# Projecting the context of batches 1 to 3 in pieces between the slots of the preceding batch's cross-attention

### What is the reference?

```python
x = x + xattn(layernorm(x), ctx)      # 16 heads of 16
x = x + self_attn(layernorm(x))       # causal, rotary
x = x + moe_ffn(layernorm(x))         # 8 experts, the best 2 weighted

def xattn(query, ctx):
    q = heads(query @ Wq + bq); k = heads(ctx @ Wk + bk); v = heads(ctx @ Wv + bv)
    attn = softmax(clip(q @ k.T * 16 ** -0.5, -1e4, 1e4))
    return merge(attn @ v) @ Wo + bo
```

### What does the change do?

The two functions become one, `context_attention`. It projects batch 0 (blocks 0 to 7) first, and each later block in four pieces of three slots: keys of either half of the features, then values of either half of the block. The pieces stand between `values` and `scores` of a slot and use PSUM bank 7; maxima, scores, the turned maxima and the output share a ring of three pairs of banks. GpSimd splits the context and the keys of the later blocks, which ScalarE copies out of PSUM first. Features are ordered by lane, and the keys lie in DRAM as 48 rows a head (leading, low, leading), so one load brings them; the two rows for the maxima come first. The second key half of batch 0 is kept in buffers and stored after pair 1 has been asked for.

```diff
-        k_parts = dram("k_parts", (2, NH, DH, S), F32)
+        k_parts = dram("k_parts", (NH, 3 * DH, S), F32)
-        project_inputs(...)
-        cross_attention(...)
+        context_attention(...)
...
+    BUFS, UNITS, RING, XRING = 4, 16, 4, 3
+    FIRST = NBLK // B
+    PV_BANK, PROJ_BANK, FLAG_ROW, FLAG_AT = 6, 7, 96, 400
+    PIECES = {}
+    for n in range(FIRST, NBLK):
+        if n < 2 * FIRST:
+            first, step = -12 + 14 * (n - FIRST) + (10 if n > FIRST else 0), 3
+        else:
+            first, step = 114 + 16 * (n - 2 * FIRST), 4
+        PIECES[n] = tuple(first + step * k for k in range(4))
+    PIECE_SLOTS = 3
+    SLOTS = range(-12, PERIODS * UNITS)
...
+    KEYS_SLOT = {2: 4, 3: 20}
+    for p in range(4, PAIRS_ALL):
+        KEYS_SLOT[p] = 16 * p - 28
+    for b in range(1, B):
+        KEYS_SLOT[8 * b] = PIECES[FIRST * (b + 1) - 1][3] + 5
...
+    def bank(*unit):
+        return 2 * (PLACE[unit] % 3)
...
+            def load_keys(p):
+                b = p % BUFS
+                wait(sp, s["s_ready"], UNITS * (p - BUFS + 1))
+                for h in range(2):
+                    sp.dma_start(k_st[b][64 * h + 2:64 * h + QROWS, :].bitcast(F32), k_parts[2 * p + h]).then_inc(s_kq[b], 16)
+                    sp.dma_start(q_st[b][64 * h:64 * h + QROWS, :].bitcast(F32), q_parts[2 * p + h]).then_inc(s_kq[b], 16)
...
+            for n in range(FIRST):
+                load_context(n + XRING)
+                store_keys(n)
+                if n % 2:
+                    store_values(n // 2)
...
+            stored(FIRST, 4)
+            load_keys(0)
+            load_values(0)
...
+            store_late_keys()
+            for g, r, jj in slots():
+                if g in context_at:
+                    load_context(context_at[g])
+                if g in item_at:
+                    store_keys(item_at[g])
+                if g in values_at:
+                    store_values(values_at[g])
+                if g in keys_at:
+                    p = keys_at[g]
...
+                    if p % 8 == 0:
+                        stored(2 * FIRST * (p // 8) + FIRST, 4 * (p // 8 + 1))
+                    load_keys(p)
+                if g in load_values_at:
+                    load_values(load_values_at[g])
...
+            def split(n):
+                g_.wait_ge(s_ctx[n % XRING], 48 * (n // XRING + 1))
+                g_.wait_ge(c_["v"], 2 * (n - 1))
+                g_.tensor_copy(x_hi[:, n % 2], ctx_a[:, n % XRING]).then_inc(c_["y_hi"], 1)
+                g_.tensor_copy(x_twice[:, n % 2], ctx_b[:, n % XRING]).then_inc(c_["y_twice"], 1)
+                g_.wait_ge(c_["y_hi"], n - FIRST + 1)
+                low_part(n)
+                g_.wait_ge(c_["y_twice"], n - FIRST + 1)
+                g_.tensor_tensor(x_last[0:R2, n % 2], ctx_b[0:R2, n % XRING], x_twice[0:R2, n % 2].bitcast(F32), ALU.subtract
+                                 ).then_inc(c_["y_last"], 1)
+
+            def split_keys(t):
+                raw = k_raw[:, t % 2]
+                g_.wait_ge(c_["raw"], t - FIRST + 1)
+                g_.wait_ge(s_store[t % 2], 48 * (t // 2))
+                g_.tensor_copy(k_split[:, t % 2, 0, :], raw).then_inc(c_["hi"], 1)
+                g_.wait_ge(c_["hi"], t - FIRST + 1)
+                g_.tensor_tensor(k_split[:, t % 2, 1, :], raw, k_split[:, t % 2, 0, :].bitcast(F32), ALU.subtract
+                                 ).then_inc(c_["lo"], 1)
...
+            def later_block(g):
+                for n, starts in PIECES.items():
+                    for k, first in enumerate(starts):
+                        rel = g - first
+                        if not 0 <= rel < PIECE_SLOTS:
+                            continue
+                        if rel == 0 and k == 0:
+                            wait_split(pe, n)
+                            pe.wait_ge(c_["vals"], 2 * n)
+                        elif rel == 0 and k < 3:
+                            pe.wait_ge(c_["raw"], item(n, k - 1) - FIRST + 1)
+                        elif rel == 0:
+                            pe.wait_ge(c_["vals"], 2 * n + 1)
+                        if k < 2:
+                            keys_piece(n, k, psum[:, PROJ_BANK, :], range(2 * rel, min(2 * rel + 2, 5)))
+                        else:
+                            values_piece(n, k - 2, psum[:, PROJ_BANK, :], range(4 * rel, min(4 * rel + 4, 10)))
...
+                p, u = of_values(r, jj)
+                if real(p):
+                    values(p, u)
+                later_block(g)
+                p, u = of_scores(r, jj)
+                if real(p):
+                    scores(p, u)
```

More of the change, by code:

```diff
@@ L144, in norm_and_turn @@
     return dve, pe
[L147 to L227, removed]
@@ new lines, in context_attention, with slots, real @@
+        c_ = {n: sem("pc_" + n) for n in names}
+        names = ("load", "turned", "q", "full", "hi", "low", "store")
+        q_ = {n: sem("pq_" + n) for n in names}
+        s_stat, s_rstd = sem("ln1_stat"), sem("ln1_rstd")
+        norm_dve, norm_pe = norm_and_turn("ln1", psum, x_sb, ident, mv, rstd, xn, xnT, q_["turned"], sem)
+        block = life.enter_context(nc.Block())
+        def slots():
+            for g in SLOTS:
+                yield g, g // UNITS, g % UNITS
+        def real(p):
+            return 0 <= p < PAIRS_ALL
@@ L502, in _, with load_context @@
         @block.sync
         def _(sp):
-            def load(i, b):
-                p = BUFS * i + b
+            def load_context(n):
+                if n >= XRING:
+                    wait_split(sp, n - XRING)
+                cols = bass.ds((n % FIRST) * KB, KB)
+                sp.dma_start(ctx_a[:, n % XRING, :], a["ctxT"][n // FIRST, 0:P, cols]).then_inc(s_ctx[n % XRING], 16)
+                for half in range(2):
+                    sp.dma_start(ctx_b[half * R2:half * R2 + R2, n % XRING, :], a["ctxT"][n // FIRST, P:DC, cols]
+                                 ).then_inc(s_ctx[n % XRING], 16)
@@ new lines, in _, with store_keys @@
+            kd = k_parts.rearrange("(b c h) (g d) t -> b c g d h t", b=B, c=FC, g=3)
+            def store_keys(t):
+                if t < FIRST:
+                    n, c = t, 0
+                    sp.wait_ge(c_["lead_hi"], t + 1)
+                    sp.wait_ge(c_["lead_lo"], t + 1)
+                else:
+                    n, c = (t + FIRST) // 2, t % 2
+                    sp.wait_ge(c_["hi"], t - FIRST + 1)
+                    sp.wait_ge(c_["lo"], t - FIRST + 1)
+                for g, part in enumerate((0, 1, 0)):
+                    sp.dma_start(kd[n // FIRST, c, g, :, :, bass.ds((n % FIRST) * KB, KB)],
+                                 k_split[:, t % 2, part, :].bitcast(F32)).then_inc(s_store[t % 2], 16)
@@ L506, in load, with stored, ones_rows @@
+            def stored(keys, values):
+                for n in range(2):
+                    sp.wait_ge(s_store[n], 48 * (keys // 2))
+                    sp.wait_ge(s_vstore[n], 16 * (values // 2))
+            def ones_rows(b):
+                for h in range(2):
+                    sp.dma_start(k_st[b][64 * h:64 * h + 2, :].bitcast(F32), k_st[0][0:2, :].bitcast(F32)).then_inc(s_kq[b], 16)
+            def load_keys(p):
+                b = p % BUFS
                 wait(sp, s["s_ready"], UNITS * (p - BUFS + 1))
@@ L529, in _ @@
[L529 to L533 removed]
+            sp.dma_start(x_sb[:], a["x"].rearrange("(t p) d -> p t d", p=P)).then_inc(q_["load"], 16)
+            sp.dma_start(ident[:], a["ident"]).then_inc(q_["load"], 16)
+            for k, name in enumerate(("xk", "xv")):
+                sp.dma_start(w_a[:, k, :], a[name + "_w"][0:P]).then_inc(c_["w"], 16)
+                for half in range(2):
+                    sp.dma_start(w_b[half * R2:half * R2 + R2, k, :], a[name + "_w"][P:DC]).then_inc(c_["w"], 16)
+                    sp.dma_start(bias[R2 + half:R2 + half + 1, k, :], a[name + "_b"]).then_inc(c_["w"], 16)
@@ new lines, in _ @@
+            load_context(0)
+            sp.dma_start(wq, a["xq_w"].rearrange("(c p) n -> p c n", p=P)).then_inc(q_["load"], 16)
+            sp.dma_start(bq[:], a["xq_b"]).then_inc(q_["load"], 16)
+            load_context(1)
+            load_context(2)
+            sp.dma_start(pick[:], a["pick"]).then_inc(s["pick"], 16)
+            sp.wait_ge(c_["const"], 2)
+            sp.dma_start(q_parts[:, 0:2, :], q_zeros.rearrange("n (r t) -> n r t", r=2)).then_inc(q_["store"], 16)
+            for n in range(FIRST):
+                load_context(n + XRING)
+                store_keys(n)
+                if n % 2:
+                    store_values(n // 2)
+                if n == 1:
+                    sp.wait_ge(q_["hi"], 4)
+                    sp.wait_ge(q_["low"], 4)
+                    for first, part in ((2, 0), (2 + DH, 0), (2 + 2 * DH, 1)):
+                        for c in range(FC):
+                            for b in range(B):
```

(211 more changed lines are left out.)

550 lines of the change are left out of this document (231 added, 319 removed).

### What does the profiler show before the change?

One profiled execution on the slowest core, in us unless ns is written; L12 is line 12 of the kernel. 1 busy time (PEld: TensorE's weight loads), 2 busy tenths in 40 slices (PEclk: granted clock), 3 DMA queues, 4 the chain that ended last, 5 costly groups with the idle time before them and its releaser, 6 DMA issues. The chain is left out here.

```text
span 1597.8 us, 31670 instructions
## 1 busy us (share of the span) xinstructions
PE 1427.1 (89%) x12152; PEld 929.2 (58%) x12152; DVE 1135.2 (71%) x1787; ACT 787.2 (49%) x1017; POOL 90.4 (6%) x63
## 2 busy tenths in 40 slices
PE   6689853999999999999999999874988999999999
PEld 4678741444444444444444444432767899999998
DVE  7467646688889888988888898153757566655554
ACT  2233320577777777777777777511761122222221
POOL 2122124000000000000000000021000000000000
PEclk9899985699999999999999999976997999999999
DMA  4999999967667766776677660015312111011100
GB/s 121 296 339 337 341 313 123 121 94 103 97 97 100 105 94 99 101 102 97 89 110 98 94 93 2 1 56 193 91 54 81 53 54 50 30 53 53 46 7 26
DMA packets 116853, 176.27 MB, mean 110 GB/s; under 512 B 13103, under 2 KB 77500, under 8 KB 113660
## 3 DMA queue, kind: packets, MB, share of 16 engines
q1 hardware_dynamic: 116732, 174.62, 52.7%
HBM read 111.48 MB, written 62.00 MB: 109 GB/s over the span
## 5 line engine op out<-in xcount | busy, mean ns | idle before, releaser
L691 DVE TENSOR_REDUCE mx<-psum 128x2 f32<-128x1024 f32 x512 | 616.4, 1222 | 78.0 <-PE psum L551 62.3
L646 ACT ACTIVATE probs<-psum 128x1024 f32<-128x1024 f32 x512 | 524.3, 1025 | 177.8 <-PE psum L574 175.7
L591 PE MATMUL psum<-probs,v_st 128*17 128x256 f32 x4096 | 332.8, 389 | 4.4 <-ACT probs L646 2.6
L574 PEld LDWEIGHTS psum<-q_st,k_st 50*128 50x128 f32 x2048 | 154.9, 187 | 232.1 <-issue 133.0
L551 PE MATMUL psum<-k_st,q_st 50*128 50x512 f32 x1024 | 234.3, 454 | 61.2 <-ACT pick L637 31.7
L574 PE MATMUL psum<-q_st,k_st 50*128 50x256 f32 x2048 | 261.5, 334 | 8.7 <-DVE mx L691 5.6
L1334 ACT ACTIVATE hid<-psum,b_cur 128x512 f32<-128x512 f32 x128 | 88.3, 690 | 251.8 <-PE psum L1302 234.9
L1314 PEld LDWEIGHTS psum<-w_parts,hid_parts 128*128 128x128 f32 x1536 | 185.4, 192 | 0.6
L1314 PE MATMUL psum<-w_parts,hid_parts 128*128 128x256 f32 x1536 | 185.6, 283 | 0.0
L1302 PE MATMUL psum<-x_parts,w_parts 128*128 128x512 f32 x768 | 180.6, 396 | 0.0
L1302 PEld LDWEIGHTS psum<-x_parts,w_parts 128*128 128x128 f32 x768 | 146.6, 192 | 31.0 <-issue 0.3
(11 more groups left out here) (164 smaller groups left out, 1461.1 us busy)
## 6 DMA issues: line engine op xcount, KB each, us to landing
k_st<-k_parts SPq DMA_DIRECT2D x192, 256.0 KB
k_parts<-kparts SPq DMA_DIRECT2D x64, 512.0 KB, 5.1
v_heads<-vals SPq DMA_DIRECT2D x16, 1088.0 KB, 8.6
v_st<-v_heads SPq DMA_DIRECT2D x32, 544.0 KB, 13.7
w<-in_e_w SPq DMA_DIRECT2D x16, 1024.0 KB, 5.1
ctx_a<-in_ctxT SPq DMA_DIRECT2D x32, 256.0 KB, 4.7
qk_stacked<-qk_bf SPq DMA_DIRECT2D x24, 256.0 KB
ctx_b<-in_ctxT SPq DMA_DIRECT2D x32, 128.0 KB, 4.6
```

The lines of the kernel that those rows point to most:

```text
L574: mm = pe.matmul(psum[:, s_banks(jj) + h, k * T:k * T + T], k_st[b][rows, c * P:c * P + P], q_st[b][rows, :], start=True, stop=True)
L591: mm = pe.matmul(psum[at:at + VW, PV_BANK + of[1] % 2, 0:T], v_st[b][:, h, c * VW:c * VW + VW], probs[:, u % RING, h, k * T:k * T + T], st ...
L646: act.activation(probs[:, u % RING], psum[:, s_banks(jj):s_banks(jj) + 2, :], ACT.Exp).then_inc(s["exp"], 1)
L691: v.tensor_reduce(mx[:, r % 2, jj, :], psum[:, m_banks(jj):m_banks(jj) + 2, :], AX.X, ALU.max).then_inc(s["m_read"], 1)
```

### What were the times without the change?

| | us |
|---|---|
| median of 3 runs | 1604.48 (1593.56 to 1617.24) |
| the profiled execution | 1599.53, span 1597.8 |
| TensorE busy | 1427.1 (89%) |
| VectorE busy | 1135.2 (71%) |
| ScalarE busy | 787.2 (49%) |
| GpSimd busy | 90.4 (6%) |

### What was predicted before the run?

The prediction took DMA to bound the projection and TensorE cross-attention. An earlier start (-138), moved products (+115), less idle (-15) and pieces (+14) summed to -24 us: 1576 us, range 1530 to 1622.

### What happened to the run time?

Run time went up by 3.5%.

The changed kernel takes 1663.89 us (median of 4, 1647.0 to 1674.39) against 1600.0 us for the kernel before (median of 4, 1593.56 to 1617.24). The ratio is 1.0348, 95% interval 1.029 to 1.0407: slower, where 1576 us was forecast. The profiled execution has a span of 1667.5 us against 1597.8 us, 69.7 us more.

What follows compares the result with a forecast made beforehand.

Steps and rivals of the forecast that it cites:

- what bounds the stage, and the products' price: Cross-attention: TensorE is full, so a moved block's 10 and 20 products cost 4.8 us, 24 blocks 115 us.
- the other engines and the DMA: Beside attention: VectorE has slack, GpSimd's eight operations a block fit, and DMA fits some 2.6 MB more a period.
- The way named for a slower end: Late key and value loads (batches 2, 3) and pieces awaiting their bank stall TensorE 50 us: near 1630 us; slower 0.11.
- the small pieces, 0.05 us each: Cross-attention on TensorE: 288 pieces switching between attention's and projection's shapes cost perhaps 0.05 us each, +14 us.
- TensorE's idle time shrinks by 15 us: Cross-attention: part of TensorE's 20 us of idle per 500 goes, since VectorE now has slack, about -15 us.
- the clock's dip shrinks: Between projection and attention: a little more gain if the clock's dip to 0.50 shrinks; no size given.
- the start: Ahead of attention: with 8 blocks projected first, the first score matmul comes near 118 us, 138 us earlier.

### Why was the prediction wrong?

**The main cause.** The change moves 24 blocks' products onto a TensorE that was already 96% busy in cross-attention. What the early start gives (124.9 us by the traces) is nearly used up by these products alone, some 115 us (24 blocks of 4.8 us); the forecast had that. What turned the change to a loss is the way the pieces were fitted in: a new wait of TensorE for VectorE in nearly every pair, a cost of each piece beside its products, and long stretches at half clock. In the forecast's sum these are the terms for the idle time (15 us less), for the pieces (14 us) and for the clock (a little less). A pair that carries a block took 29.12 us instead of 22.68. VectorE's flag is its test, from a pair's maxima, whether the scores have to be clipped. With the flag read one maximum earlier, each piece issued whole, and TensorE kept busy before the first pair, the same move took 1582.84 us, 81 us less than the changed kernel (1663.89) and 0.9865 of the kernel before (0.9787 to 0.9944). By the traces of these two kernels, 40.6 us of this lie in the first three pairs, which the changed kernel spent mostly at half clock, 30.3 us in the next 19 pairs and 11.5 us in the last ten. Of the edits measured alone the flag's brought most: 1622.07 us, 42 us less.

**Right: what bounds the stage, and the products' price.** The prediction priced a block at 4.8 us of products on a full TensorE. The trace agrees (about 0.23 us for 512 columns, 0.12 for 256), and in the run with the three edits a pair with a block takes 27.5 us against 22.2 without, 5.3 us for products and four pieces' extra cost. With four fifths of the products left out and each piece whole the kernel took 1569.94 us, 69 us less than with whole pieces and all products (1639.37), and 86 us less between executions at the same mean granted clock (1553.28 and 1639.24 us at 0.933); the products left out come to 92 us at the forecast's prices. The forecast of 1576 us is near what the three edits together measured; it is the forecast of a better version of this change.

**Right: the other engines and the DMA.** They were said to fit. VectorE's maximum stayed at 1.22 us, TensorE waited for no DMA after the first pair, and the run with most of the products left out, but with all splits, copies, loads and stores, was the fastest of all. The way named for a slower end, late loads of keys for batches 2 and 3 and pieces waiting for their one bank, did not happen.

**Wrong: the small pieces, 0.05 us each.** Traces show about 0.20 us for each, so 288 pieces have 58 us in them and not 14. Yet issuing each piece whole, with 8 pieces fewer a block, shortened a usual pair by only 0.5 us, as the wait for the flag grew in their place (19.0 us instead of 11.0 over 18 pairs). With that wait gone as well a pair fell from 28.50 to 27.53 us. So this term was mis-sized; in the time, whole pieces alone brought 24.5 us (1639.37), of which about 8 us are left between executions at the same mean clock (1639.24 and 1647.0 us at 0.933).

**Wrong: TensorE's idle time shrinks by 15 us.** The idle time that the prediction meant did go: from 300 to 1020 us the score products had waited 19.7 us for VectorE's maxima, and no longer did. But the prediction put no price on the move of the turned maxima and the output out of banks of their own into the ring. Their bank is free only after VectorE has read the flag, which stood behind one more maximum: 28 waits, 21.6 us. With that read put one maximum earlier the waits were gone and the time fell by 42 us, to 1622.07; about 29 us of it are left between executions at like mean clock (1618.02 us at 0.934, 1647.0 at 0.933). The order of instructions on an engine with slack made a wait for the engine without.

**Wrong: the clock's dip shrinks.** It grew. Before, attention ran at 0.50 from 256 to 295 and from 303 to 312 us; in the changed kernel from its start at 131.5 to 222 us and from 246 to 290 us. TensorE fell to 0.50 at about 109 us, after waits of 0.7 us between the pieces of block 8, stayed there through the 19.5 us wait for the first keys, and then through 78 us of back-to-back work (144 to 222 us). After 24 us at 1.00 it fell again, 2 us behind a wait of 1.06 us for the flag; 13 such waits of up to 0.6 us from 290 to 700 us did not bring it down. A slot with two products of 512 columns took 3.29 us at 0.50 and 1.88 at 1.00. Pairs 1 and 2 took 81.3 us, and 57.8 in the run with whole pieces, where the clock came back at about 164 us: 23 us there alone. Products added in the wait kept the clock at 1.00 to the first mixed slots and no longer. What the clock costs in all can only be estimated, from the mean granted clock of each execution, which counts waits too: at 0.933 the changed kernel took 1647.0 us, at 0.934 the kernel before took 1613.21, so of the 64 us between the medians about 34 remain at like clock and about 30 go with the clock. What holds it down in these slots stays open; in every run in which it came back sooner the pieces were whole or the wait for the flag was gone.

The Trainium skill, "TensorE: Matmul & The Clock Gate", Part 1, has activity release the clock. The trace agrees for the rise in the run with whole pieces (0.89 from 160 to 180 us, 19.79 us of it busy), and not for the 44.00 of 44.00 us busy at 0.50.

**Wrong by 13 us: the start.** It was expected at 118 us, 14 of them for the first keys, and came at 131.5. The work ahead of the first keys ended 8 us late, at 112 us, and the wait for the keys took 19.5 us. The DMA was not the limit all the time: from 65.4 us TensorE waited 16.7 us for a context block that was asked for behind 24 query stores, whose issuing took SP 19.7 us, and from 65 to 75 us the DMA engines' share was 0.54. No run tested this.

### What carries over to other kernels?

Work that hides behind a transfer is free only where it stands; moved beside a stage whose limit is the same engine, it is paid there in full. Compare both prices per unit first: here a block gave back 5.2 us of start (124.9 / 24) and cost 6.4 us of attention, and 4.8 us in the version with the three edits. When buffers are put in one ring, ask of each who frees it and what that engine does first: one instruction order was worth 42 us here. And price what comes with each piece put between products of another tile shape on TensorE as a term of its own, from a slot with one product and a slot with none; then look whether a wait takes the place of what is saved there.

### What did the runs show of the hardware that was not expected?

- TensorE's granted clock can stay at 0.50 while the engine is busy all the time: 44.00 of 44.00 us in the changed kernel, 79.83 of 80 us in the run with added products, where it had been 1.00 until about 157 us. The execution time follows: the four executions of the run with added products took 1637 to 1693 us at mean clocks of 0.953 to 0.916, and the four of the changed kernel 1647 to 1674 us at 0.933 to 0.913.
- Taking away a wait of up to 1.1 us in nearly every pair gave back twice its length: 21.6 us of waits, 42 us of time. At like mean clock it is 29 us; the rest went with a higher clock, seen in pairs 1 and 2 (64.7 instead of 81.3 us).
- One product put between products of another tile shape costs about 0.20 us besides its own 0.235.
